# Another order of the first loads and first steps in a fused adapter, norm and mixture-of-experts kernel

### What is the reference?

```python
# adapter and norm, weights picked by ids
z = relu(einsum('bsh,bhk->bsk', x, Wd) + bd)
y = x + einsum('bsk,bkh->bsh', z, Wu) + bu
n = (y - mean(y)) * rsqrt(var(y) + 1e-5) * g + b
# router, shared MLP, experts
probs = softmax(n @ gate_w + gate_b)
values, indices = top_k(probs, 2)
values = values / (sum(values) + 1e-9)
mlp = lambda v, w1, b1, w2, b2: gelu(v @ w1 + b1) @ w2 + b2
out = x + n + mlp(n, shared) + sum_over_chosen(values * mlp(n, expert))
```

### What was edited?

The bias of the gate is issued last of ScalarE's first loads, with a semaphore of its own, and only the first use of it (in `choose`) waits for that; the maxima wait for three small loads instead of four. ScalarE issues block 1's x behind the first shared weight. For blocks 0 and 1 the adapter's up bias is issued ahead of the adapter, and block 0's gain and bias ahead of block 1's loads. ScalarE takes the first weight's sum ahead of block 1's relu, and block 2's relu behind block 0's turned copy. TensorE's order of the first steps and the number of its warming matmuls change: 14, 8 and 6 instead of 20, none and 12.

```diff
-        d_b2s = sem("d_b2s")
+        d_b2s, d_gate = sem("d_b2s"), sem("d_gate")
...
                 r = sp.value_load(idt[0:1, b:b + 1], min_val=0, max_val=NE - 1)
+                if b < 2:
+                    sp.dma_start(ups[:, b % 3, :], vecs[bass.ds(r, 1), 0:D].broadcast_to([P, D])).then_inc(d_up[b % 3], 16)
                 sp.dma_start(wpk[:, b % 3, :], wpack[bass.ds(r, 1), :, :].rearrange("a p n -> p (a n)")).then_inc(d_wp[b % 3], 16)
-                sp.dma_start(ups[:, b % 3, :], vecs[bass.ds(r, 1), 0:D].broadcast_to([P, D])).then_inc(d_up[b % 3], 16)
+                if b >= 2:
+                    sp.dma_start(ups[:, b % 3, :], vecs[bass.ds(r, 1), 0:D].broadcast_to([P, D])).then_inc(d_up[b % 3], 16)
...
             load_adapter(0)
+            load_gb(0)
             load_xT(1)
             load_adapter(1)
-            load_gb(0)
             load_gb(1)
...
-            for b in range(2):
+            def load_first(b):
                 act.dma_start(acc_of(b), x[b].rearrange("(j p) d -> p j d", p=P)).then_inc(d_x[b], 16)
+
+            load_first(0)
             for dst, src in ((gnb_t[:, :], gnb.rearrange("t e (a c) -> (t e a) c", c=32)),
                              (b1t[:, :, :], b1),
-                             (gw[:, :, :], gate_w.rearrange("(k p) e -> p k e", p=P)),
-                             (gb[:, :], gate_b.rearrange("(a e) -> a e", a=1).broadcast_to([P, NE]))):
+                             (gw[:, :, :], gate_w.rearrange("(k p) e -> p k e", p=P))):
                 act.dma_start(dst, src, allow_slow_non_contiguous=True).then_inc(d_small, 16)
             load_shared(0)
+            load_first(1)
+            act.dma_start(gb[:, :], gate_b.rearrange("(a e) -> a e", a=1).broadcast_to([P, NE]), allow_slow_non_contiguous=True).then_inc(d_gate, 16)
...
             relu(0)
+            unit_sums(0)
             relu(1)
-            unit_sums(0)
             load_shared(1)
-            relu(2)
             unit_high(0)
             high_turned(0)
+            relu(2)
             high_turned(1)
...
-            dve.wait_ge(d_small, 64)
+            dve.wait_ge(d_small, 48)
...
+                    dve.wait_ge(d_gate, 16)
                 dve.scalar_tensor_tensor(L, LG[:, :, 0:NE], LS, bc(gb[:, 0:NE].unsqueeze(1), [P, 4, NE]), ALU.mult, ALU.add).then_inc(v_own, 1)
...
-            warm(20)
+            warm(14)
...
             up(0)
+            warm(8)
             down(1)
+            unit_bound(0)
             up(1)
-            unit_bound(0)
+            turn(0)
             down(2)
-            turn(0)
             up(2)
-            warm(12)
+            warm(6)
             turn(1)
             down(3)
```

### Where does the old version spend its time?

The page is one execution under the profiler, slowest core; times in us unless marked ns, Lnnn a source line. Parts: engine busy times, 40 slices in busy tenths (PEclk is TensorE's granted clock), DMA queues, the critical chain, the costliest instruction groups (busy, mean ns, idle before and its releaser), DMA issues.

```text
span 621.6 us, 16955 instructions
## 1 busy us (share of the span) xinstructions
PE 596.2 (96%) x5119; PEld 484.7 (78%) x5119; DVE 498.0 (80%) x1218; ACT 386.1 (62%) x666; POOL 404.6 (65%) x326
## 2 busy tenths in 40 slices
PE   7889999999999999999999999999999999999993
PEld 3556576677666678888878888888888999899882
DVE  3999878977867866998989898989897677888862
ACT  1776956776867747766676767676754455455450
POOL 3453868887646612559678686858697566666682
PEclk8999999999999999999999999999999999999998
DMA  8999679694675954676556766666634454243322
GB/s 282 291 221 244 175 177 290 146 271 110 155 120 182 289 135 149 145 124 143 122 128 105 147 129 140 129 139 128 94 50 71 62 67 61 54 67 64 45 25 28
DMA packets 119046, 85.52 MB, mean 138 GB/s; under 512 B 71346, under 2 KB 106418, under 8 KB 118962
## 3 DMA queue, kind: packets, MB, share of 16 engines
q1 hardware_dynamic: 100802, 60.64, 40.0%
q0 software_dynamic: 15600, 21.12, 20.2%
q10 hardware_dynamic: 2560, 2.69, 1.3%
HBM read 43.21 MB, written 24.42 MB: 109 GB/s over the span
## 4 chain that ended last, share of the span: by engine, by line
PE 77%; DMA 3%; DVE 2%; SPq 1%; issue 1%; another core or an unknown queue 0%; POOL 0%; ACT 0%; POOLq 0%; DVEq 0%
PE Y L1561 30%; PE H L1535 29%; PE Y L1453 9%; PE H L1438 7%; DMA xT<-wreg 2%; SPq L369 1%; DMA wreg<-wreg 1%; PE U L1372 1%; PE Z L1361 1%; DVE wreg L984 0%; DVE wreg L837 0%; POOLq L120 0%; DVE hh L1284 0%; DVE hl L1286 0%
## 5 line engine op out<-in xcount | busy, mean ns | idle before, releaser
L779 ACT ACTIVATE hf<-H,prme 128x256 f32<-128x256 f32 (+1 forms) x312 | 149.2, 544 | 93.4 <-issue 77.3
L1535 PE MATMUL H<-xT,wreg 128*128 128x256 f16 (+1 forms) x1872 | 194.3, 263 | 0.5 <-ACT hf L779 0.2
L1561 PE MATMUL Y<-wreg,hh 128*128 x1136 | 188.4, 273 | 1.1 <-DVE hl L1286 1.0
L1535 PEld LDWEIGHTS H<-xT,wreg 128*128 x1872 | 169.2, 98 | 18.9 <-issue 1.2
L1561 PE MATMUL Y<-wreg,hl 128*128 x568 | 154.8, 273 | 0.0
L1561 PEld LDWEIGHTS Y<-wreg,hh 128*128 128x128 f16 x1136 | 111.1, 98 | 15.8 <-issue 1.8
L1286 DVE SCALAR_TENSOR_TENSOR hl<-hf,prme,hh 128x512 f16<-128x512 f32 (+1 forms) x156 | 117.6, 754 | 5.5
L1284 DVE TENSOR_SCALAR hh<-hf,prme 128x512 f16<-128x512 f32 (+1 forms) x156 | 92.5, 593 | 29.2 <-ACT hf L779 26.8
L610 POOL DMA_INDIRECT out_y<-hl,xgm x38 | 69.6, 1832 | 60.4 <-DVE hl L1313 44.2
L599 POOL TENSOR_SCALAR b2w<-b2t,wsel 128x256 f32<-128x256 f32 x71 | 99.2, 1633 | 15.0 <-DVE wsel L1301 9.5
L557 POOL DMA_INDIRECT xs_rows<-wreg x64 | 73.3, 1145 | 29.3 <-issue 16.9
(11 more groups left out here) (208 smaller groups left out, 664.6 us busy)
## 6 DMA issues: line engine op xcount, KB each, us to landing
stage<-in_w SPq DMA_DIRECT2D x16, 1024.0 KB
b2t<-in_b SPq DMA_DIRECT2D x39, 128.0 KB
wreg<-in_wpack SPq DMA_DIRECT2D x16, 256.5 KB, 4.3
wreg<-in_xt SPq DMA_DIRECT2D x16, 256.0 KB
wreg<-in_vecs SPq DMA_DIRECT2D x16, 256.0 KB
wreg<-wreg POOLq DMA_DIRECT2D x16, 256.0 KB, 5.7
out_y<-wreg SPq DMA_DIRECT2D x16, 256.0 KB, 2.6
wreg<-in_x SPq DMA_DIRECT2D x14, 256.0 KB, 6.0
```

The source lines that it names most:

```text
L779: act.activation(hf[:, c, half * w:(half + 1) * w], H[c][:, half * w:(half + 1) * w], ACT.Gelu_apprx_tanh, bias=pr[:, ch:ch + 1], scale=pr ...
L1535: m = pe.matmul(H[c][:, half * w:(half + 1) * w], we[:, bass.ds(e + h * 2048 + k * 1024 + col, P)], xp[:, a + k, 0:w], start=i == 0, stop= ...
L1561: m = pe.matmul(result(n, j), hx[:, n % 2, c * w + j * P:c * w + (j + 1) * P], we[:, bass.ds(e + 4096 + h * 2048 + c * D, D)], start=c == ...
```

### What were the times without the change?

| What | Value |
|---|---|
| Time, median of 3 runs (lowest to highest) | 620.74 us (619.79 to 620.97) |
| Profiled execution, span | 621.6 us |
| Its own busy time: PE, DVE, ACT, POOL | 596.2, 498.0, 386.1, 404.6 us |
| 8.00 to 16.00: PE busy, granted clock, DMA share | 5.45 us, 0.79, 1.05 |
| 16.00 to 26.30: PE busy, granted clock, DMA share | 8.67 us, 1.00, 1.01 |
| 26.30 to 45.00 (18.70 us): PE busy, granted clock, DMA share | 16.61 us, 1.00, 0.88 |
| Issue of gate_w, gate_b, first shared weight (ACT) | 2.79, 3.28, 3.80 us |
| Issue of block 0's adapter and up bias (SP) | 3.00, 3.54 us |
| 20 warming matmuls from 1.66; 12 from 20.88 | 6.32 us; 2.75 us |
| Sum over the first shared weight (ACT) | starts 16.04, 1.90 + 0.19 us |
| Up projection of block 1 (PE) | 16.20 to 17.33 |
| First shared gemm1 (PE) | starts 26.33 |

### Did it help?

Run time stayed within half a per cent, up by 0.47%.

The changed kernel is slower: a ratio of 1.0047 to the kernel before, 95% interval 1.0033 to 1.0061, which is 2.9 us (2.0 to 3.8) of 620.24 us. Its median is 622.95 us over 18 runs (620.8 to 625.32), that of before 620.24 us over 18 runs (617.73 to 622.43). The profiled execution of the changed kernel took 622.9 us and shows a span of 621.1 us, one near the middle of its runs. The profiled execution of before shows a span of 621.6 us; at the same distance of 1.8 us between time and span it took about 623.4 us (an estimate), more than any of its 18 runs. So the two spans say nothing of the difference, and the early stages are compared instead.

What follows compares the result with a forecast made beforehand. The prediction took one serial chain before the first shared GEMM, not TensorE's peak, as the bound. Its sum was 620.7 - 2.0 (earlier down projection) + 0.3 (later loads) = 619.0 us, range 617.2 to 621.3.

Steps and rivals of the forecast that it cites:

- Step 1: VectorE's maxima, which wait for gate_b until 9.35, could start at 6.3, 3.0 us sooner, with gate_w issued at 2.79.
- Step 2: Block 0's down projection then waits for its adapter, landing 4.8 us after issue, about 8.3; it starts 2.0 us sooner.
- Step 3: TensorE's start and second turn: six fewer warming matmuls at each stand in idle time; no cost given.
- Step 4: Ahead of block 1's down projection: 8 warming matmuls, about 1.8 us, fall largely into slack between 17.33 and 19.14.
- Step 5: After 26.3: a quarter to a half of the 2.0 us may be lost waiting for later loads; 0.3 us added.
- The other side named: Block 1's first activation, behind ScalarE's 2.1 us w1 sum, slips to 18.1 if w1 lands near 16: 621.8 us; slower 0.12.

### Why was the prediction wrong?

**The main cause.** The changed kernel is 2.9 us slower because of the new order of SyncE's loads, which puts 128 KB of bias ahead of block 0's adapter, the load that TensorE's first down projection waits for. The adapter lands at 11.5 us; TensorE stands idle for 4.3 us for it and then runs at half its clock for 6.8 us. With SyncE's order of loads alone put back (the adapter ahead of its bias, block 0's gain and bias behind block 1's loads), the adapter landed at 8.5, the projections ran at the full clock, and the kernel took 620.02 us, a ratio of 1.0005 (0.9984 to 1.0026) to the kernel before, against 1.0047 (1.0033 to 1.0061) for the changed kernel. The clock's share of the loss is shown as far as the first shared GEMM (`gemm1`), not in the time.

**Step 1, held: the wait for the gate's bias.** Without it the maxima over the small tensors, which VectorE takes first, were to start at 6.3 instead of 9.35; they started at 6.21. With this part alone in the kernel before, the first gemm1 started at 24.29 instead of 26.33, and the time was 618.7 us (ratio 0.9981, 0.9961 to 1.0). That these 2.0 us are the prediction's 2.0 us is luck: it reckoned with a down projection 2.0 us sooner, but that started 1.2 us sooner (9.10 for 10.32), and 0.8 us came from an up projection at the full clock (1.13 instead of 1.90 us), for which the sum had no term.

**Step 2, failed: the landing of block 0's adapter at "about 8.3".** The prediction took the median of six adapter loads, 4.8 us from issue to landing, for a load whose queue had just been given 128 KB more ahead of it. Measured from issue to landing: 8.0 us in the changed kernel; 5.5 us with SyncE's order put back; 3.4 us with both queues' orders put back and the gate's bias still last. Nor was the load late in the kernel before: its packets ended at 6.6 us. The bias now ahead of it took 5.0 us of its queue, longer than the adapter with twice the bytes (2.4 us), and what the new order won was small: GpSimd's sum of bias and x started 0.5 us sooner (9.68 for 10.15). So the first down projection started at 11.56, 1.24 us later than before instead of 2.0 us sooner. The forecast gain of 2.0 us (a time of 619.0 us) became a loss at this step.

**Step 3, failed: fewer warming matmuls "stand in idle time".** The prediction gave them no cost, and its sum had no term for the clock. In the changed kernel TensorE's warming ends at 6.3 and, but for one short product at 6.87, it waits until 11.56. The granted clock was then 0.50 until about 18.3, and block 0's two projections took 2.07 and 2.08 us instead of the 1.13 us that each takes at the full clock. The Trainium skill, page "TensorE: Matmul & The Clock Gate", section "Part 1: The HAM clock gate", states that the throttled clock is the default and that activity releases it; the trace agrees, at 0.50 from about 11.5 us, when work came back after the idle stretch, and at 1.00 from about 18.3, after 6.8 us of nearly unbroken work. With 16 more warming matmuls in the idle time the projections took 1.13 us each and the gemm1 started at 27.37 instead of 29.51, 2.1 us sooner; the adapter landed 0.25 us sooner there, so about 1.9 of the 3.2 us by which the gemm1 was late hang on the clock. The time of that kernel, 621.42 us (ratio 1.0043, 1.0019 to 1.0067), is too uncertain to show the same at the end.

**Step 4, nearly held: the slack for block 1.** Eight warming matmuls ahead of block 1's projections were to fall largely into slack, as VectorE came to block 1 late. They took 2.99 instead of 1.8 us, mostly at half the clock, and used the slack up: block 1's up projection ended at 21.62, when VectorE was free at 21.52. That cost about 0.1 us. What the prediction did not see is the second turn, the transposition of block 1: block 2's up projection waited 1.25 us for an activation that now stands behind the turned copy, and it and six warming matmuls held the turn until 26.89, while block 1's norm was done at 26.06. That is 0.8 us. The steps are not the cause of the outcome: with all steps changed and the loads put back but for the gate's bias the kernel took 619.23 us (ratio 0.9985, 0.9961 to 1.0008), and with the steps put back and all changed loads 623.21 us (1.0041, 1.0016 to 1.0067).

**Step 5, not settled: what of an early shift reaches the end.** The prediction took a quarter to a half off its gain for waits behind the first gemm1. The delay of 3.2 us at the first gemm1 became 2.9 us (2.0 to 3.8), so most of it arrived; the gain of 2.0 us with the gate's bias alone became 1.2 us (0.0 to 2.4). The second interval allows the whole and half, and less.

**The other side named** in the prediction, 621.8 us, was the right direction by another way. There ScalarE's sum over the first shared weight was to wait for that weight until 16 and push block 1's activation. The weight landed at 11.4, ahead of the sum at 14.05, and block 1's activation at 19.96 waited 3.92 us for the second down projection, not for the sum.

**Left open.** With ScalarE's order of loads put back (the gate's bias still last) and SyncE's changed, the adapter landed as late (7.9 us from issue), the first gemm1 started at 29.53, and the kernel took 624.21 us (1.0065, 1.0041 to 1.009). Whether its further 1.1 us over the changed kernel are real is not settled, since the intervals overlap. Nor is it shown why 128 KB of bias took 5.0 us: ScalarE's queue with the 1 MB weight had 64 to 81% of the DMA engines from 6 to 9 us, but from 5 to 6 us all engines together were busy to 0.51 only. In the kernel before the bias took 4.1 us, although ScalarE's queue moved only 0.02 MB in each of the two us from 5 to 7. The moved load of block 0's gain and bias was not tried by itself.

### What carries over to other kernels?

The first load that an engine waits for goes ahead of every load that is needed later, even a small one: 128 KB ahead of the adapter on the same queue brought it 3.0 us later here (11.5 for 8.5), and 5.0 us later with ScalarE's old order (11.4 for 6.4). A median time to landing is no estimate for a load whose place in its queue is changed, and bytes alone are none either: look up in the trace how long the load that is put ahead took. And when a wait for one small load is taken away, look at what the engine waits for next, and at its clock when that wait ends.

### What did the runs show of the hardware?

Two queues shared the DMA engines far from evenly by bytes: from 8 to 9 us of the changed kernel 0.06 MB for SyncE's queue and 0.31 MB for ScalarE's, whose packets were more than twice as large. A 128 KB bias, one row of 1 KB for each of 128 partitions, took 2.4 to 5.0 us from its first packet to its last in the eight traces of this case, and a 256.5 KB adapter 1.6 to 4.0 us. A 4 KB load spread over 128 partitions (the gate's bias) landed 6.0 us after issue in the kernel before; with it alone moved last, the maxima that waited for it started 2.7 us sooner (6.62 for 9.35). And an idle wait cost TensorE more than its length: a down projection begun 1.24 us later put the up projection's end 2.4 us later, at half the clock.
